# Router logits with tokens on partitions, and the second biases loaded without a wait

### What is the reference?

```python
logits = tokens @ Wr + br                      # 256 -> 8 experts
probs = softmax(logits, axis=-1)
expert = argmax(probs, axis=-1)
max_prob = take_along_axis(probs, expert[:, None], axis=-1)
h = relu(einsum('td,edh->teh', tokens, W1) + b1[None])
y = einsum('teh,ehd->ted', h, W2) + b2[None]
out = take_along_axis(y, expert[:, None, None], axis=1)[:, 0, :]
return (out * max_prob).reshape(x.shape)
```

### What does the change do?

The router's weights are kept as eight columns instead of 64. For each block of 128 tokens, the transposed block is the stationary operand and the eight columns stream, so the logits come out with tokens on partitions; the copy of the logits and the transposes back are gone. These products are made one pair of blocks behind the transposes. VectorE adds the bias of a sequence after it has measured the next one and before it normalizes it; until now this was done a sequence later. In the expert stage the second biases are loaded without waiting for the fourth gather; in the first layer the weight stores stand behind that load on the same engine.

```diff
-        wr = sb("wr", [P, KD, R_PAD])
+        wr = sb("wr", [P, KD, E])
...
-        logits_ps = ps("logits_ps", [HALVES * R_PAD, HALF])
-        tokens_ps = ps("tokens_ps", [P, HB, HALVES * R_PAD])
+        tokens_ps = ps("tokens_ps", [P, SEQ_BLOCKS, E])
...
-            def copy_logits(b):
-                dve.wait_ge(logits_made, b + 1)
-                nc.vector.tensor_copy(logits_t[:], logits_ps[:]).then_inc(logits_copied, 1)
-
             def add_bias(b):
                 dve.wait_ge(tokens_made, b + 1)
-                for h in range(HALVES):
-                    ins = nc.vector.tensor_tensor(
-                        logits[:, bass.ds(b * SEQ_BLOCKS + h * (HB), HB), :],
-                        tokens_ps[:, :, h * R_PAD:h * R_PAD + E],
-                        br[:].unsqueeze(1).broadcast_to([P, HB, E]), ALU.add)
-                ins.then_inc(tokens_used, 1)
+                nc.vector.tensor_tensor(
+                    logits[:, bass.ds(b * SEQ_BLOCKS, SEQ_BLOCKS), :], tokens_ps[:],
+                    br[:].unsqueeze(1).broadcast_to([P, SEQ_BLOCKS, E]), ALU.add).then_inc(tokens_used, 1)
...
             measure(1)
+            add_bias(0)
+
             def turn(b):
                 normalize(b)
-                copy_logits(b - 1)
                 measure(b + 1)
-                add_bias(b - 1)
+                add_bias(b)
 
             later_sequences(dve, 1, B - 1, turn)
             normalize(B - 1)
-            copy_logits(B - 2)
-            add_bias(B - 2)
-            copy_logits(B - 1)
             add_bias(B - 1)
...
-            def by_expert(b):
-
-                pe.wait_ge(turned_used, b * PAIRS + PAIRS)
-
-                for c in range(KD):
-                    for h in range(HALVES):
-                        last = nc.tensor.matmul(logits_ps[h * R_PAD:(h + 1) * R_PAD, :], wr[:, c, :],
-                                                xn_t[:, c, h * HALF:(h + 1) * HALF],
-                                                start=(c == 0), stop=(c == KD - 1))
-                last.then_inc(logits_made, 1)
-
-            def by_token(b):
-
-                pe.wait_ge(logits_copied, b + 1)
-                for t in range(HB):
-                    last = nc.tensor.transpose(tokens_ps[:, t, :], logits_t[:, t * P:(t + 1) * P],
-                                               k.ident[0:HALVES * R_PAD, 0:HALVES * R_PAD])
-                last.then_inc(tokens_made, 1)
...
+            def rate_pair(b, pair):
+
+                pe.wait_ge(turned_used, b * PAIRS + (pair + 1))
+                if pair == 0:
+                    if isinstance(b, int) and b == 0:
+                        pe.wait_ge(small_in, k.small_loads[layer])
+                    else:
+                        pe.wait_ge(tokens_used, b)
+                for j in range(pair * 2, pair * 2 + 2):
+                    for c in range(KD):
+                        last = nc.tensor.matmul(tokens_ps[:, j, :], xn_t[:, c, j * P:(j + 1) * P], wr[:, c, :],
+                                                start=(c == 0), stop=(c == KD - 1))
+                if pair == PAIRS - 1:
+                    last.then_inc(tokens_made, 1)
+
+            def rate(b):
                 for pair in range(PAIRS):
...
+                    turn_pair(b, pair)
+                    if pair:
+                        rate_pair(b, pair - 1)
+                rate_pair(b, PAIRS - 1)
+
+            rate(0)
             if first:
                 nc.tensor.transpose(b1_ps[:], b1_rows[:], k.ident[0:E * KH, 0:E * KH]).then_inc(b1_made, 1)
...
+            later_sequences(pe, 1, B, rate)
...
         @block.sync
         def _(sp):
-            sp.wait_ge(x_in[AHEAD - 1], 16)
             sp.dma_start(b2[:], k.b2_dram).then_inc(b2_in, 16)
```

More of the change, by code:

```diff
@@ L148, in route @@
         xn_t = sb("xn_t", [P, KD, T])
-        wr = sb("wr", [P, KD, R_PAD])
+        wr = sb("wr", [P, KD, E])
         br = sb("br", [P, E])
-        logits_t = sb("logits_t", [HALVES * R_PAD, HALF])
         logits_upto = sb("logits_upto", [P, BLOCKS * E])
@@ L228, in route @@
         turned_used = sem("turned_used")
-        logits_made = sem("logits_made")
-        logits_copied = sem("logits_copied")
         tokens_made = sem("tokens_made")
@@ L296, in _ @@
         def _(act):
-            act.dma_start(wr[:, :, 0:E], k.wr_dram).then_inc(small_in, 16)
+            act.dma_start(wr[:], k.wr_dram).then_inc(small_in, 16)
             act.dma_start(br[:], k.br_dram).then_inc(small_in, 16)
@@ L343, in _ @@
             nc.vector.memset(begin[:], 0.0)
-            nc.vector.memset(wr[:, :, E:R_PAD], 0.0)
             ordered(nc.vector.memset(eps[:], EPS))
@@ L543, in _ @@
         def _(pe):
-            def transpose(b):
-                for pair in range(PAIRS):
[L546 to L549, removed]
-                        for c in range(KD):
[L551 to L554, removed]
@@ L575, in _, with turn_pair @@
-            transpose(0)
-            pe.wait_ge(small_in, k.small_loads[layer])
+            def turn_pair(b, pair):
+                pe.wait_ge(xn_made, b * SEQ_BLOCKS + (pair + 1) * 2)
+                if pair >= 2:
+                    pe.wait_ge(turned_used, b * PAIRS + (pair - 1))
+                for j in range(2):
+                    for c in range(KD):
+                        last = nc.tensor.transpose(turned[pair % 2][:, j, c, :],
+                                                   xn(b, slice(pair * 2 + j, pair * 2 + j + 1))[
+                                                       :, 0, c * P:(c + 1) * P], k.ident[:])
+                last.then_inc(turned_made, 1)
@@ L577, in _ @@
+            def rate(b):
+                for pair in range(PAIRS):
+                    turn_pair(b, pair)
[3 more added lines that the diff above has]
+            rate(0)
             if first:
                 nc.tensor.transpose(b1_ps[:], b1_rows[:], k.ident[0:E * KH, 0:E * KH]).then_inc(b1_made, 1)
[L579 to L583, removed]
@@ L585, in _ @@
-            later_sequences(pe, 1, B, turn)
-            by_token(B - 1)
+            later_sequences(pe, 1, B, rate)
             pe.wait_ge(chosen_made, 1)
```

### What does the profiler show before the change?

How to read it: one execution, slowest core, us unless ns; L and a number is a source line. 1 busy time by engine, 2 the same in 40 slices (tenths; PEclk the granted TensorE clock), 3 DMA queues, 4 the chain that set the end, 5 groups by cost and what they waited for, 6 DMA issues and landing times. The chain is left out here.

```text
span 1130.5 us, 21573 instructions
## 1 busy us (share of the span) xinstructions
PE 943.0 (83%) x6191; PEld 570.5 (50%) x6192; DVE 843.5 (75%) x2181; ACT 569.0 (50%) x993; POOL 367.1 (32%) x529
## 2 busy tenths in 40 slices
PE   4516999945888499999999999999999872599995
PEld 2305888944765233334433344334433341589995
DVE  6794677737999678886888678887885087588885
ACT  3522444423554346665666666665667731144442
POOL 1753455532442112222122112222122201255552
PEclk9657999986999799999999999999999986799998
DMA  8726522213794795454255456543110067333330
GB/s 298 224 73 228 215 75 73 73 47 101 256 302 186 186 149 77 76 77 57 42 111 73 61 75 114 77 77 50 28 57 21 1 221 263 112 106 111 103 102 17
DMA packets 86242, 129.95 MB, mean 115 GB/s; under 512 B 11245, under 2 KB 53263, under 8 KB 85904
## 3 DMA queue, kind: packets, MB, share of 16 engines
q1 hardware_dynamic: 76592, 104.24, 37.5%
q0 software_dynamic: 8736, 24.66, 7.0%
q10 hardware_dynamic: 832, 0.02, 0.0%
HBM read 77.24 MB, written 52.17 MB: 114 GB/s over the span
## 5 line engine op out<-in xcount | busy, mean ns | idle before, releaser
L1562 ACT ACTIVATE p_v<-s_ps 128x1024 f32<-128x1024 f32 (+3 forms) x384 | 300.7, 815 | 163.2 <-PE s_ps L1712 161.2
L974 DVE TENSOR_REDUCE top_scores<-side 128x1 f32<-128x512 f32 (+2 forms) x330 | 211.2, 681 | 52.9 <-PE side L964 31.1
L959 PE MATMUL side<-k,q 96*128 96x512 bf16 (+2 forms) x720 | 207.8, 332 | 10.4 <-DMA k<-k_parts 7.7
L1712 PE MATMUL s_ps<-q,k 99*128 99x512 bf16 (+3 forms) x768 | 189.6, 329 | 10.0 <-DMA q<-top_rows 5.5
L1695 PE MATMUL sum_ps<-p_v,v 128*32 128x512 f32 (+3 forms) x1536 | 165.5, 503 | 2.0 <-POOL p_v L1514 1.9
L1606 DVE CUSTOM_DVE_ANT_0 side<-side,wide_mask 128x384 f32<-128x384 f32 (+1 forms) x240 | 145.1, 643 | 29.0 <-PE side L959 28.9
L1514 POOL TENSOR_SCALAR_AFFINE_SELECT p_v<-p_v 128x256 f32<-128x256 f32 x256 | 102.5, 406 | 187.2 <-ACT p_v L1562 186.1
L959 PEld LDWEIGHTS side<-k,q 96*128 96x128 bf16 x720 | 61.9, 97 | 167.6 <-issue 81.7
L733 ACT CAST h_high<-h_cols 128x256 fp32r<-128x256 f32 x156 | 63.5, 407 | 129.3 <-DVE h_cols L799 121.3
L799 DVE TENSOR_SCALAR h_cols<-h_cols_ps,b_t 128x128 f32<-128x128 f32 x312 | 87.9, 344 | 34.5 <-PE h_cols_ps L868 34.2
L1712 PEld LDWEIGHTS s_ps<-q,k 99*128 99x128 bf16 x768 | 71.8, 99 | 70.8 <-ACT p_v L1562 21.1
(11 more groups left out here) (211 smaller groups left out, 1739.3 us busy)
## 6 DMA issues: line engine op xcount, KB each, us to landing
q<-q_parts SPq DMA_DIRECT2D x96, 128.0 KB, 4.6
k<-k_parts SPq DMA_DIRECT2D x96, 128.0 KB, 7.3
raw<-in_L_ffn_W_dram SPq DMA_DIRECT2D x32, 256.0 KB, 3.1
w_rest_saved<-w_rest SPq DMA_DIRECT2D x16, 512.0 KB, 13.5
v_rows<-p_v SPq DMA_DIRECT2D x16, 512.0 KB, 8.0
v<-v_rows SPq DMA_DIRECT2D x16, 512.0 KB, 9.1
w_rest<-w_rest_saved SPq DMA_DIRECT2D x16, 512.0 KB, 5.7
q_parts<-p_parts SPq DMA_DIRECT2D x8, 768.0 KB, 3.5
```

What stands on the lines that cost most here:

```text
L959: last = nc.tensor.matmul(bank[:, m * keys:(m + 1) * keys], q[0:LANES, hd, i * P:(i + 1) * P], kk[0:LANES, hd, h * HALF:h * HALF + keys], ...
L974: return nc.vector.reduce_max(k.top[:, h, hd:hd + len(pieces), i], bank[:, 0:len(pieces) * keys].rearrange("q (m n) -> q m n", n=keys), AX_X)
L1562: nc.scalar.activation(probs[t % 2][:, p, :, 0:n], s_ps[p][:, :, 0:n], ACT.Exp).then_inc(probs_made[p], 1)
L1712: last = nc.tensor.matmul(s_ps[p][:, a, 0:n], kk[G % GROUPS][:, p * 2 + a, j * P:(j + 1) * P], q[G % GROUPS][:, p * 2 + a, first:first + n ...
```

### What were the times without the change?

| | |
|---|---|
| time, median of 3 | 1131.24 us (1131.18 to 1134.39) |
| the profiled execution's own time | 1132.22 us |
| its span | 1130.5 us |
| first routing, from the first statistics to the last slot step | 6.5 to 88.0 us |
| second routing, likewise | 909.3 to 971.2 us |
| granted TensorE clock, 914 to 919 us | 0.50 |
| granted TensorE clock, 926 to 933 us | 1.00 |
| second expert stage: load of the second biases, in the chain that ended last | 979.84 us, 7.62 us long |
| VectorE's idle time ahead of their first use there | 0.98 us |
| busy share of the span: PE, DVE, ACT, POOL | 83%, 75%, 50%, 32% |

### Faster or slower?

Run time went up by 2.7%.

The kernel after the change takes 1164.31 us (median of 4 runs, 1162.86 to 1165.51) against 1131.82 us before on the same chips: ratio 1.0272, 95% interval 1.0251 to 1.0293. It is slower by about 31 us by that ratio (32.5 us between the two medians), far outside the range that was forecast. The profiled execution took 1163.26 us, with a span of 1161.2 us.

The account below looks back on a forecast made before the run. The prediction took VectorE to set the order in routing. Its terms, -2.8 - 0.8 + 1.5 - 0.8 + 2.0 + 0.7 - 1.0, sum to -1.2 us, so 1130.0 us, range 1125.0 to 1134.5.

Parts of the forecast that it names:

- the first, slow sequence should lose 1.5 us: Second routing: VectorE waits for a sequence's logits before normalizing the next; the first sequence, at half clock, loses 1.5 us.
- the new loads: Routing: 32 weight loads a sequence, tokens being stationary; 0.20 us each at half clock, 3 to 6 us of TensorE.
- half clock throughout as its rival: Routing: 48 loads take 9.6 us against VectorE's 7.3, each sequence loses 2.3 us; near 1139 us; chance of slower 0.17.
- the first routing would gain 0.8 us: First routing: gains only 0.8 us, because small VectorE steps reached earlier fall under GpSimd's weight subtractions.
- The tail: Second routing, last normalization to last bias addition: shrinks from 6.3 to about 3.5 us, a gain of 2.8 us.
- the two copies no longer made inside the loop: Second routing's loop: two unneeded copies leave VectorE's path, a gain of some 0.8 us.
- Steps that fall under GpSimd: First routing: small VectorE steps, reached earlier, run beside GpSimd's weight subtractions, where a seven-element copy took 1.28 us.
- The biases' load: Expert stages: moved ahead of first gathers, costs 2.0 us in the first layer, 0.7 in the second; saves 1.0 of waiting.
- its worst case: First gather under the weight stores: 6.7 us from issue to use, against 3.0 us for a first gather before.

### Why was the prediction wrong?

**The main cause is that TensorE never left half clock in the second routing.** Half clock is a granted clock of 0.50, its lower level of 1.2 GHz. With tokens as the stationary operand each sequence needs 16 transposes and 32 passes of eight columns, each with a load of its own. At 0.50 a pass took 0.22 us, so that TensorE needed more than 10 us a sequence where VectorE had needed 7.3, and the sequences came 11.5 us apart; the second routing lost 16.3 of the 31 us. It was shown by widening the products to 128 columns of mostly zeros, with the order and the number of loads kept: the clock went to 1.00, a sequence took 7.3 us, 14 us came back in the second routing and 4 in the first, and the ratio to before fell from 1.0252 to 1.0076 (both with the biases' load in its old place).

**The step that failed: "the first, slow sequence should lose 1.5 us".** The prediction sized the new loads as 3 to 6 us of TensorE a sequence, and that was near: 32 passes took 7.0 us at half clock and 3.8 at full clock. What was wrong was the clock they would run at. It charged one slow sequence and took it that the clock would rise behind it, as it had before the change. But there the clock rose right behind the first sequence's 512-column products, and the change took those away. In place of the 1.5 us, the three steps from the first normalization to the fourth lost 13.1 us in the second routing. The prediction named half clock throughout as its rival, at 1139 us. That was undersized too: it counted the loads alone, 9.6 us against 7.3, while VectorE now also waits for the end of each sequence's products before the next normalization, and it priced neither a longer tail nor a loss in the first routing.

The Trainium skill, page "TensorE: Matmul & The Clock Gate", section "LDWEIGHTS (loading the stationary operand)", gives a load's time as its columns over 1.2 in ns, which makes an estimate of 107 ns for 128. With the products widened to 128 columns and the clock at 1.00 a load took 0.12 us, near that; at 0.50 it was 0.22, twice as much, and there the measurement decides.

**The order of the work is the second cause, and the prediction took it for a gain.** It forecast that the first routing would gain 0.8 us; the first routing lost 11.3 us. With narrow products left in and only the old order restored (all transposes first, the bias a sequence later), it took 89.62 us, against 100.66 with the new order and 89.29 before, and the whole kernel 1149.4 us, 1.58% over before instead of 2.52% (both with the biases' load in its old place). The trace of the first routing shows two waits that the prediction did not price there: the third pair's transposes stood behind products that waited until 16.2 us for the router's weights, and VectorE sat idle for 5.0 us for the first sequence's logits before it could normalize the second. Which of the two weighs more there was not taken apart. In the second routing the order is the smaller part: adding the bias a sequence later with two banks shortened it by 3.7 us.

**The tail, from the last normalization to the last bias addition in the second routing, was forecast to shrink by 2.8 us, from 6.3 to about 3.5; it grew to 8.7.** The way was not wrong in itself: with 128 columns, and so at full clock, the same new order had a tail of 4.5 us, 1.8 less than before. But the step from the first normalization to the second, still at half clock in part, took 9.6 us against 6.7, and the second routing was 2.1 us longer than before. With 128 columns and the old order its tail was 6.0 us, the second routing was no shorter than before (63.20 against 63.09), and the kernel's ratio was 0.9998 (0.9978 to 1.0018): no gain that can be measured. What the two copies no longer made inside the loop are worth, 0.8 us in the forecast, was not measured by itself.

**Steps that fall under GpSimd.** The prediction had small VectorE steps reach GpSimd's weight subtractions by coming earlier, and be slowed there. They came 9.2 us later, but GpSimd's subtractions ended 11.7 us later, so that two steps more were caught, each 1.19 us instead of 0.17: about 2 of the 11.3 us that the first routing lost.

**The biases' load: right in direction, undersized.** It was charged 2.0 and 0.7 us for the first gathers against 1.0 us of waiting. The gathers lost 4.3 and 1.2 us. Some 2 us of it came back between the first gather's use and the second routing: that stretch was 815.05 and 815.22 us in the two kernels with the load moved ahead, 816.99 to 819.90 in the others. Moved alone in the kernel before, the load cost 0.27% (0.06 to 0.48), about 3 us. The first gather took 7.8 us there, more than the 6.7 us that the prediction had as its worst case. The Trainium skill, page "DMA: Bandwidth & Descriptors", section "Queues, rings and completion order", says that each DMA engine takes turns between the queues that have work; that a gather is held up by a load and stores of another queue agrees with the 3.0 us that became 7.8.

### What carries over to other kernels?

A form with fewer columns is priced at the clock that it will leave, not at the one that the wider form had earned: look in the profile at what TensorE was streaming when its clock rose, and ask whether the change takes that away. Turning stationary and moving operand around to save a transposition buys a load for every pass; where the loads outlast the work beside them, the engine that was free becomes the limit. And a consumer moved ahead in the program, to save a step at the end, puts a new wait into every turn of the loop.

### What did the runs show of the hardware that was not expected?

Busy time and granted clock went apart. In a stretch of 10 us of the second routing, with eight-column products in the old order, the profile has TensorE busy for 10.00 us with transposes and passes, and the granted clock was 0.50. With 128 columns in the passes and the new order it read 0.50 from 924 to 930 us and 1.00 from 930 to 955, though TensorE had gaps there (21.0 of 25 us busy).

At the start of an execution the granted clock in the view can't be taken as it stands: in the first routing after the change (11 to 25 us) it reads 1.00, while eight loads took 1.78 us, as they did at a reading of 0.50 in the second routing. The durations say half clock in both.

```profile
11.00:25.00 14.00, 10.67 (x49) 10.14 (x49) 6.17 (x26) 2.54 (x5) 0.00 (x0) 1.00 0.96 327
```
